# Vision-tower layer on eight cores: shorter arctanh chains and a new order of work in the attention stage

## The chip, the cores and the metric

One Trainium2 chip, eight cores, each with two of the sixteen channels; the cores don't talk to each other. A core has five engines with a queue of instructions each, run in order: TensorE (PE, its weight loads PEld) for matrix products, VectorE (DVE) and GpSimd (POOL) for elementwise work and VectorE for reductions, ScalarE (ACT) for functions, SyncE (SP) for queueing DMAs. Engines wait for each other by semaphores. The metric is the device time of the slowest core in microseconds (us).

## The reference

A state-space block makes 512 values per token, then one attention layer and one gated feed-forward layer follow, each with a residual and a layer norm. What matters here:

```python
qkv = einsum('bsd,df->bsf', layernorm(h), W_in)          # 16 channels, 256 tokens, 512 wide
Q, K = rope(Q), rope(K)                                  # 16 heads of 32
probs = softmax(Q @ K.T / sqrt(32)); ctx = probs @ V
h = layernorm(h + ctx @ W_out + h)
...
def _ternary_quant(w):
    s = mean(abs(w))
    return round(tanh(w / (s + EPS))) * arctanh(s)
def _linear_bit(x, w, g):                                # act_quant: 8-bit rows, 127 / max(abs)
    return act_quant(rmsnorm(x, g)) @ ternary_quant(w).T
h = layernorm(h + h + linear_bit(silu(linear_bit(h, w1, g1)) * linear_bit(h, w2, g2), w3, g3))
```

## The kernel before

Three phases follow each other in every engine's queue: the state-space block (to about 90 us), `attention_phase` (L953) and `ffn_phase` (L1886). Nothing plans the order at run time: each engine has a hand-written function `it(c, cur, nxt, nn, prev)` that the loop `run` calls for c = 0, 1, 2, and an instruction that waits holds everything behind it in its queue. In iteration c an engine works on the attention of channel c (`cur`), on the projections of channel c + 1 (`nxt`) and on the output of channel c - 1 (`prev`); as there are two channels, iteration 0 has `cur` and `nxt`, iteration 1 `cur` and `prev`, iteration 2 only the end of `prev`. An opening ahead of the loop makes channel 0's Q, K and V.

One iteration has two halves. In the first, TensorE makes eight groups of scores (L1244), and VectorE takes the row maxima of each (`row_max`, L1501, eight reductions of 128x1024); between them TensorE makes the next channel's Q and K projections, `query_or_key` (12 matmuls each, L351 to L354), which VectorE moves out (`projection.out`, L415). Projections share two PSUM banks in turn. The negated maxima are transposed (L1266), copied to a row and broadcast into Q (L1535, L1537), so that the second scores come out with the maximum taken off. In the second half TensorE makes transposed scores pair by pair (`scores`, L1298), ScalarE their exponentials (`exps`, L1391, two of 128x1024 per group of four heads), and TensorE the context of a group (`context`, L1270): P times V and, for the denominators, a product with ones. In channel 0 the keys of a group are first added in pairs by GpSimd (`sum_keys`, L1103, two additions per group), and the product with ones runs over the sums; in the last channel (`direct`, L1063) it runs over P itself. VectorE divides (`context_out`, L1508), ScalarE copies the high half of the result to fp16 (`ctx_high`), GpSimd subtracts for the low half (`context_low`), and TensorE multiplies with W_out (`output`, or `last_outputs` for channel 1).

Around this the engines do the next channel's rotation (`rotate`: tokens 0 to 127 on GpSimd, 128 to 255 on VectorE), its high parts (`high`, `high_again`, ScalarE), low parts (`low_parts`), stacks of Q and K (TensorE) with their copies (`stack_out`, ScalarE), values, and the feed-forward weights: a weight's absolute values are summed in four quarters (`sum_abs`, L161, ScalarE), summed over partitions (TensorE), inverted (`invert`, VectorE), put through tanh (`squash`, L188, ScalarE) and rounded (`round`, L195, VectorE). w3 has w2's slot: the load of a quarter of w3 is queued on SP as soon as VectorE has rounded that quarter of w2. The arctanh of each weight's mean is one chain on GpSimd of one-column instructions (`Arctanh`, L1829): a start, three halvings (`halve`, 15 links) and a series (16 links), each link waiting for the one before.

At the end of channel 1 the feed-forward layer begins: gains times the normalised rows (`first_gains`, L1657, GpSimd; `gains`, L1642), sums of squares (ScalarE), maxima (`largest`, VectorE), a power (`power`, GpSimd), scales (VectorE), quantisation (`quantise`, ScalarE, with `quantise_second` on VectorE), and transposes (`inputs`, TensorE). A dummy Silu (L1445) makes ScalarE load its function table ahead of the hidden layer. The last norm of channel 1 needs GpSimd's power (L1820) too, behind the third arctanh chain. In `ffn_phase` four tiles of 128 tokens follow, each with four chunks of two products (L2024), Silu (L2063), product (`value`, L2146) and so on; this phase is not changed.

## Time and profile before

| | |
|---|---|
| median of 3 runs | 276.37 us (276.28 to 277.92) |
| the profiled execution | 276.73 us |
| its span, slowest core (core 5) | 274.8 us (cores: 268.2 to 274.8) |
| busy, share of the span: PE, DVE, ACT, POOL | 68, 78, 67, 68% |
| chain that ended last, by engine | POOL 37%, PE 20%, DVE 16%, issue 14%, ACT 7%, DMA 3% |

The profile is of the slowest core of one execution. Times count from the span's start. In rows by time, "x2" behind a form means that so many like instructions stand together, the second number is the time from the first start to the last end, and the bracket tells how long the engine stood idle before them and which instruction of which engine ended that. The chain is followed back from the last instruction, at each step to what released it. In the table of a stretch the engines stand in the order PE, PEld, DVE, ACT, POOL, with the number of instructions, then TensorE's granted clock as a share of 2.4 GHz.

### The profile page before, as it was taken

The numbers are of one execution on the slowest core, as the hardware profiler recorded it, in microseconds if no ns is written. First come the engines' busy times: TensorE is split into PE (matmuls) and PEld (weight loads), VectorE is DVE, ScalarE is ACT, GpSimd is POOL, SyncE is SP. The second block draws the span as 40 slices with busy tenths as digits, with TensorE's granted clock in tenths as the row PEclk, the third lists the DMA queues.
The fourth block names the chain that finished last, engine by engine and source line by source line (L and its number), as shares of the span: only waits on it lengthen the run. The fifth ranks groups of instructions, "written<-read, shape, count | busy, mean of one in ns | idle before, by whom it ended". The sixth has DMA issues, their size and how long they took to land.

```text
span 274.8 us, 5424 instructions; the slowest of 8 cores (268.2 to 274.8 us)
## 1 busy us (share of the span) xinstructions
PE 187.5 (68%) x2062; PEld 100.5 (37%) x2062; DVE 213.5 (78%) x365; ACT 184.4 (67%) x261; POOL 187.3 (68%) x333
## 2 busy tenths in 40 slices
PE   0198138453538986799849999286778387979871
PEld 0043007332434445445423655043434133444430
DVE  3799996996895885849996788934895479798983
ACT  2797776589775399648865697873544299787730
POOL 2598997999992087773859977788527686663600
PEclk9999757799575997959975999759599989999999
DMA  6997340422661997000008754000000000001011
GB/s 118 291 348 290 137 172 10 153 79 79 130 256 49 340 303 249 2 0 0 0 10 281 237 162 156 0 2 0 2 1 0 0 1 2 0 0 42 0 47 68
DMA packets 8665, 27.61 MB, mean 100 GB/s; under 512 B 1712, under 2 KB 1712, under 8 KB 7472
## 3 DMA queue, kind: packets, MB, share of 16 engines
q1 hardware_dynamic: 8640, 27.27, 30.8%
q8 instruction: 16, 0.26, 0.4%
q14 instruction: 9, 0.07, 0.1%
HBM read 23.86 MB, written 1.05 MB: 91 GB/s over the span
## 4 chain that ended last, share of the span: by engine, by line
POOL 37%; PE 20%; DVE 16%; issue 14%; ACT 7%; DMA 3%; SPq 1%; POOLq 0%; DVEq 0%; ACTq 0%
POOL w_chunk L1109 3%; DMA attn_ln<-L_attn_ln_b 3%; PE ps L351 3%; PE ps L2013 3%; PE ps L352 2%; PE ps L354 2%; PE ps L641 2%; POOL PT L1967 2%; POOL wi_lo L1648 2%; PE ps L2024 2%; POOL w L799 2%; POOL first_of_third L801 1%; PE ps L1181 1%; PE ps L1284 1%; POOL CT_lo L1101 1%
## 5 line engine op out<-in xcount | busy, mean ns | idle before, releaser
L2024 PE MATMUL ps<-w,wi_hi 128*128 128x512 f16 x128 | 30.6, 392 | 5.3 <-DVE PT L2146 4.5
L188 ACT ACTIVATE slot<-slot,w_inv 128x2048 f32<-128x2048 f32 x12 | 23.4, 1994 | 9.6 <-DVE w_inv L183 9.0
L641 PE MATMUL ps<-w 128*32 128x32 f32 x512 | 13.8, 227 | 21.3 <-DVE w L905 8.9
L1967 POOL TENSOR_TENSOR PT<-PT,wi_hi 128x512 f32<-128x512 f32 x15 | 19.2, 1288 | 9.8 <-ACT QT L2044 5.1
L641 PEld LDWEIGHTS ps<-w 128*32 128x32 f32 x512 | 12.5, 139 | 25.3 <-DVE w L905 16.3
L2024 PEld LDWEIGHTS ps<-w,wi_hi 128*128 128x128 f16 x128 | 12.3, 100 | 21.8 <-DVE PT L2146 5.9
L351 PE MATMUL ps<-wi_hi,xT_hi 128*128 128x512 f16 x48 | 20.2, 422 | 0.0
L352 PE MATMUL ps<-wi_lo,xT_hi 128*128 128x512 f16 x48 | 20.2, 421 | 0.0
L1397 ACT ACTIVATE PT<-ps 128x1024 f32<-128x1024 f32 x16 | 15.5, 1020 | 6.5 <-PE ps L1305 6.5
L1504 DVE TENSOR_REDUCE mneg<-ps 128x4 f16<-128x1024 f32 x16 | 18.9, 1215 | 0.2 <-PE ps L1244 0.2
L1515 DVE RECIPROCAL cf<-ps 128x256 f32<-128x256 f32 x8 | 14.0, 1751 | 3.3 <-PE ps L1294 2.3
L263 PE MATMUL ps<-slot,lnb_b 128*128 128x512 f32 x24 | 12.4, 681 | 6.0 <-DMA slot<-L_attn_W_in 6.0
L799 POOL TENSOR_TENSOR w<-ga,f_re 128x768 f32<-128x768 f32 x8 | 15.5, 1934 | 0.8 <-DVE ga L531 0.7
L1109 POOL TENSOR_TENSOR w_chunk<-PT 128x512 f32<-128x512 f32 x8 | 13.5, 1712 | 3.3 <-ACT PT L1397 3.3
L1305 PE MATMUL ps<-QT,KT 112*128 112x256 f16 x64 | 12.0, 345 | 5.4 <-ACT PT L1397 3.7
L1284 PE MATMUL ps<-PT,V 128*32 128x256 f32 x128 | 12.5, 525 | 4.3 <-DVE cf L1517 4.3
L2063 ACT ACTIVATE KT<-ps,f_d 128x512 f32<-128x512 f32 x16 | 10.8, 680 | 6.8 <-PE ps L2024 6.8
L1244 PE MATMUL ps<-KT,QT 96*128 96x256 f16 x64 | 9.8, 291 | 6.5 <-DVE mneg L1504 6.0
L354 PE MATMUL ps<-wi_hi,xT_lo 128*128 128x512 f16 x48 | 13.3, 403 | 0.0
L195 DVE TENSOR_SCALAR w<-slot 128x2048 f16<-128x2048 f32 x8 | 12.8, 1618 | 0.0
L2146 DVE TENSOR_TENSOR PT<-ps,KT 128x512 f32<-128x512 f32 x16 | 10.9, 684 | 2.3 <-PE ps L2024 1.4
L609 PE MATMUL ps<-ga,mats 128*128 128x512 f32 x8 | 6.0, 846 | 9.3 <-DVE ga L531 6.9
(308 smaller groups left out, 630.2 us busy)
## 6 DMA issues: line engine op xcount, KB each, us to landing
slot<-L_ffn_w SPq DMA_DIRECT2D x12, 1024.0 KB, 8.2
w_chunk<-L_ffn_w SPq DMA_DIRECT2D x8, 512.0 KB, 4.4
slot<-L_attn_W_in SPq DMA_DIRECT2D x4, 768.0 KB, 11.5
f_re<-w SPq DMA_DIRECT2D x4, 288.0 KB, 2.8
f_im<-w SPq DMA_DIRECT2D x4, 288.0 KB, 3.4
slot<-L_attn_W_out SPq DMA_DIRECT2D x1, 1024.0 KB, 17.0
wi_hi<-L_ffn_g SPq DMA_DIRECT2D x1, 1024.0 KB, 7.4
out<-X SPq DMA_DIRECT2D x4, 256.0 KB, 2.0
```

The costliest lines, as they stand in the source:

```text
L188: act.activation(self.piece(i), self.piece(i), ACT.Tanh, scale=self.inv[:, w:w + 1]).then_inc(self.squashed, 1)
L351: pe.matmul(out, ah(k), bh(k), start=(k == 0), stop=False)
L352: pe.matmul(out, ah(k), bl(k), start=False, stop=False)
L354: ins = pe.matmul(out, al(k), bh(k), start=False, stop=(k == KD - 1))
L641: ins = pe.matmul(ps[QUADRANT * e:QUADRANT * (e + 1), bank, col + lo:col + NY * NB], r1[:, b, hh].rearrange("p u v -> p (u v)"), src[:, hh ...
L799: tt(t1[:, b, :, 1:], ga[:, h, :].unsqueeze(2).to_broadcast(tshape), f_re[:, h, Y].unsqueeze(3).to_broadcast(tshape), ALU.mult).then_inc(s ...
L1109: pool.tensor_tensor(psum_ring[y % 4], PT[:, y % 4, :, 0, :], PT[:, y % 4, :, 1, :], ALU.add).then_inc(a_sum, 1)
L1284: pe.matmul(out[h][:, 0:S], V[:, kt, hh * DH:(hh + 1) * DH], PT[:, (hh // 2) % 4, hh % 2, kt, :], start=(kt == 0), stop=(kt == 1), skip_gr ...
L1397: act.activation(PT[:, y % 4].rearrange("p h k q -> p h (k q)"), ps[:, PAIRS[pr], :], ACT.Exp, scale=SCALE).then_inc(a_exp, 1)
L1504: dve.tensor_reduce(mneg[:, j % 2, 4 * (j // 2):4 * (j // 2) + 4], ps[:, PAIRS[j % 2], :].rearrange("p b (h k) -> p (b h) k", h=2), AX.X, ...
L1967: pool.tensor_tensor(u3[:, cols], v[:, cols], g3[:, cols], ALU.mult).then_inc(K["f_u3"], 1)
L2024: ins = pe.matmul(ps[:, 2 * i + j % 2, :], qT[:, t, i, k, :], wT[:, k, 512 * j:512 * j + 512], start=(k == 0), stop=(k == KD - 1))
```

## The change

- **Arctanh.** Pairs of links become one `tensor_scalar` with a per-partition scalar operand: a halving has 11 links instead of 15, the series 10 instead of 16. The third chain's three halvings stand together ahead of GpSimd's two powers; its series stays behind the last low part.
- **w2's sums.** The first quarter's `sum_abs` moves from the opening into iteration 0, so that four stand there together; TensorE's sum over partitions and VectorE's inversion move from behind score group 3 to behind group 5. Two of w2's four tanh move back into the second half, and the fourth rounding behind the fourth `context_out`.
- **Channel 0, projections.** The next Q/K products stand behind score groups 1, 3, 5 and 7 instead of 3, 5, 7 and the transposes; VectorE moves the first three out behind maxima 1, 3 and 5.
- **Channel 0, exponentials.** Group 1's exponentials stand ahead of the second tokens' high parts.
- **Denominators.** In channel 0 groups 0 and 3 take them directly from P; GpSimd adds keys for groups 1 and 2 only, which then need no wait for a free ring slot.
- **Channel 1.** The first gains go from GpSimd to VectorE, behind the normalisation. The quantised tile's transposes stand ahead of all output products. The dummy Silu stands behind the last `ctx_high`, and the second tile's scales behind the last `context_out`.

```diff
-    def direct(c):
-        return c == B - 1
+    SUMMED = (1, 2)
+    def direct(c, g):
+        return c == B - 1 or g not in SUMMED
...
                 for y in (2 * g, 2 * g + 1):
                     pool.wait_ge(a_exp, 8 * c + y + 1)
-                    if g >= 2 or prev:
-                        pool.wait_ge(a_pv, 4 * c + g - 1)
...
             if c == 1:
                 front.arctanh.start(pool, third)
-                front.arctanh.halve(pool, third)
-                for t in range(TT):
-                    front.first_gains(pool, t, t)
+                for _ in range(Arctanh.HALVINGS):
+                    front.arctanh.halve(pool, third)
                 front.power(pool, 0)
                 front.power(pool, 1)
-            if cur and not direct(c):
-                sum_keys(0)
+            if cur and not direct(c, 1):
                 sum_keys(1)
                 sum_keys(2)
             if cur:
                 context_low(0)
-            if cur and not direct(c):
-                sum_keys(3)
...
-                if nxt and j in (3, 5, 7):
-                    projection.query_or_key(pe, r.of("E", j // 2 - 1), j // 2 - 1)
-                if c == 0 and j == 3:
+                if nxt and j in (1, 3, 5, 7):
+                    projection.query_or_key(pe, r.of("E", j // 2), j // 2)
+                if c == 0 and j == 5:
                     weights.sum_partitions(pe, 1)
...
-            if nxt:
-                projection.query_or_key(pe, r.of("E", 3), 3)
...
-                    pe.wait_ge(a_sum, 8 * c + 2 * g + 2)
+                    pe.wait_ge(a_sum, 2 * SUMMED.index(g) + 2)
...
-                last_outputs(last_outputs_in, c, (0, 1))
                 front.inputs(pe, 0, 3)
-                last_outputs(last_outputs_in, c, (2,))
+                last_outputs(last_outputs_in, c, (0, 1, 2))
...
-        weights.sum_abs(act, 1, 0)
...
             if c == 0:
-                for i in range(1, weights.QUARTERS):
+                for i in range(weights.QUARTERS):
                     weights.sum_abs(act, 1, i)
-                for i in range(weights.QUARTERS):
-                    weights.squash(act, 1, i)
+                weights.squash(act, 1, 0)
+                weights.squash(act, 1, 1)
...
                 high_again(c, 0)
-                high(c, 1)
             if cur:
                 exps(1)
+            if nxt:
+                high(c, 1)
...
                 ctx_high(0)
+            if c == 0:
+                weights.squash(act, 1, 2)
+            if cur:
                 exps(3)
                 ctx_high(1)
             if c == 1:
                 front.quantise(act, 0)
+            if c == 0:
+                weights.squash(act, 1, 3)
...
-                act.activation(front.set_in[:], front.set_in[:], ACT.Silu).then_inc(front.K["f_table"], 1)
...
                 ctx_high(3)
             if c == 1:
+                act.activation(front.set_in[:], front.set_in[:], ACT.Silu).then_inc(front.K["f_table"], 1)
                 front.quantise(act, 1, (0,))
...
-                if nxt and j in (3, 5):
-                    projection.out(dve, r.of("E", j // 2 - 1), j // 2 - 1)
-                    if j == 3:
-                        weights.invert(dve, 1)
+                if nxt and j in (1, 3, 5):
+                    projection.out(dve, r.of("E", j // 2), j // 2)
+                if c == 0 and j == 5:
+                    weights.invert(dve, 1)
...
-                projection.out(dve, r.of("E", 2), 2)
                 projection.out(dve, r.of("E", 3), 3)
...
                 norm.normalise(dve, c - 1)
+                dve.wait_ge(norm.out, TT * c)
             if c == 1:
+                for t in range(TT):
+                    front.first_gains(dve, t, t)
                 weights.round(dve, 2, 0)
...
                 weights.round(dve, 1, 2)
-                weights.round(dve, 1, 3)
...
                 context_out(2)
-            if c == 1:
-                front.scales(dve, 1, 1)
-                front.factor(dve, 1)
...
                 context_out(3)
+            if c == 0:
+                weights.round(dve, 1, 3)
             if c == 1:
+                front.scales(dve, 1, 1)
+                front.factor(dve, 1)
                 weights.round(dve, 2, 1)
+                front.quantise_second(dve, 1)
                 weights.round(dve, 2, 2)
-                front.quantise_second(dve, 1)
...
-        L(tt(rest, s, s, ALU.mult))
-        L(ts(rest, rest, -1.0, 1.0, ALU.mult, ALU.add))
-        L(ts(rest, rest, 1e-30, None, ALU.max))
+        L(ts(rest, s, s, -1.0, ALU.mult, ALU.mult))
+        L(ts(rest, rest, 1.0, 1e-30, ALU.add, ALU.max))
         L(tt(root, rest, half, ALU.pow))
-        L(tt(x, root, root, ALU.mult))
-        L(tt(x, x, rest, ALU.mult))
+        L(ts(x, root, root, rest, ALU.mult, ALU.mult))
         L(ts(x, x, -0.5, 1.5, ALU.mult, ALU.add))
-        L(tt(root, root, x, ALU.mult))
-        L(tt(root, root, rest, ALU.mult))
+        L(ts(root, root, x, rest, ALU.mult, ALU.mult))
         L(ts(root, root, 1.0, 1.0, ALU.mult, ALU.add))
         L(tt(rest, root, one, ALU.pow))
-        L(tt(x, rest, root, ALU.mult))
-        L(ts(x, x, -1.0, 2.0, ALU.mult, ALU.add))
-        L(tt(rest, rest, x, ALU.mult))
-        L(tt(s, s, rest, ALU.mult))
+        L(ts(x, root, rest, -1.0, ALU.mult, ALU.mult))
+        L(ts(x, x, 2.0, rest, ALU.add, ALU.mult))
+        L(ts(s, s, x, 1.0, ALU.mult, ALU.mult))
...
         for k in (11, 9, 7, 5, 3, 1):
-            L(tt(sum_, sum_, square, ALU.mult))
-            L(ts(sum_, sum_, 1.0, 1.0 / k, ALU.mult, ALU.add))
+            L(ts(sum_, sum_, square, 1.0 / k, ALU.mult, ALU.add))
```

## Rows read from the trace of the kernel before

**Rows 1.** Chain of waits, 95 to 222 us: start, length, what

```profile
100.54 1.90 ACT w L161 x2
...
121.87 1.71 PE ps L354 x4
...
126.39 0.86 PE ps L354 x4
...
204.39 1.28 ACT L1445
```

**Rows 2.** VectorE by time, 115 to 124: start, length, instruction [idle before <-releaser]

```profile
115.02 4.70 DVE L1504 TENSOR_REDUCE mneg<-ps 128x4 f16<-128x1024 f32 x4
123.61 0.75 DVE L415 SCALAR_TENSOR_TENSOR qk<-ps,unq,qkv_bias 128x512 f32<-128x512 f32 x1 [3.90 <-PE ps L354]
```

**Rows 3.** A stretch: length, busy us per engine, granted clock, DMA share, GB/s

```profile
118.00:124.00 6.00, 6.00 (x21) 2.76 (x19) 2.10 (x3) 1.94 (x3) 4.04 (x21) 0.53 0.00 0
```

**Rows 4.** TensorE in order of time, 133 to 138 us

```profile
133.46 1.04 PE L1305 MATMUL ps<-QT,KT 112*128 112x256 f16 x8
...
136.63 1.07 PE L1284 MATMUL ps<-PT,V 128*32 128x256 f32 x16
```

**Rows 5.** ScalarE in order of time, 125 to 154 us

```profile
125.04 7.68 ACT L188 ACTIVATE slot<-slot,w_inv 128x2048 f32<-128x2048 f32 x4 [5.09 <-DVE w_inv L183]
...
139.70 0.62 ACT L1352 CAST qs<-qk 128x512 f16<-128x512 f32 x1 [2.64 <-DVE qk L1055]
...
140.75 1.93 ACT L1397 ACTIVATE PT<-ps 128x1024 f32<-128x1024 f32 x2
...
152.11 1.92 ACT L1369 COPY QT<-ps 96x1024 f16<-96x1024 f16 x2 [1.48 <-PE ps L1181]
```

**Rows 6.** GpSimd in order of time, 149 to 163 us

```profile
149.50 3.49 POOL L1109 TENSOR_TENSOR w_chunk<-PT 128x512 f32<-128x512 f32 x2 [0.16 <-ACT PT L1397]
...
157.70 0.20 POOL L1856 TENSOR_TENSOR arctanh<-arctanh 128x1 f32<-128x1 f32 x1
...
162.57 0.67 POOL L1101 TENSOR_TENSOR CT_lo<-cf,CT_hi 128x256 f16<-128x256 f32 x1
```

**Rows 7.** VectorE in order of time, 139 to 163 us

```profile
139.59 1.75 DVE L1515 RECIPROCAL cf<-ps 128x256 f32<-128x256 f32 x1
...
141.71 3.42 DVE L195 TENSOR_SCALAR w<-slot 128x2048 f16<-128x2048 f32 x2
...
162.71 2.34 DVE L1504 TENSOR_REDUCE mneg<-ps 128x4 f16<-128x1024 f32 x2
```

**Rows 8.** VectorE in order of time, 178 to 217 us

```profile
178.01 1.23 DVE L1537 COPY QT<-mrow 16x4096 f16<-16x4096 f16 x1
...
188.12 1.22 DVE L1704 TENSOR_REDUCE f_amaxb<-wi_lo 128x2 f32<-128x1024 f32 x1 [6.70 <-POOL wi_lo L1648]
...
216.91 1.93 DVE L1825 TENSOR_SCALAR X<-qkv_bias,mv,rs 128x512 f32<-128x512 f32 x2 [5.10 <-POOL rs L1820]
```

**Rows 9.** TensorE in order of time, 194 to 220 us

```profile
194.25 1.93 PE L1284 MATMUL ps<-PT,V 128*32 128x256 f32 x16 [4.34 <-DVE cf L1517]
...
208.31 3.62 PE L2024 MATMUL ps<-w,wi_hi 128*128 128x512 f16 x16
...
219.49 6.11 PE L2024 MATMUL ps<-w,wi_hi 128*128 128x512 f16 x20 [4.53 <-DVE PT L2146]
```

**Rows 10.** GpSimd in order of time, 172 to 180 us

```profile
172.90 0.19 POOL L1877 TENSOR_TENSOR arctanh<-arctanh 128x1 f32<-128x1 f32 x1
...
177.31 0.70 POOL L1820 TENSOR_TENSOR rs<-ve,minus_half 128x2 f32<-128x2 f32 x1
...
179.96 1.50 POOL L1858 TENSOR_SCALAR arctanh<-arctanh 128x1 f32<-128x1 f32 x1
```

**Rows 11.** GpSimd in order of time, 26 us

```profile
26.10 0.37 POOL L508 TENSOR_SCALAR qk<-qk,small 128x128 f32<-128x128 f32 x1
```

**Rows 12.** DMA issues: line, engine, count, KB each, median us to landing

```profile
slot<-L_ffn_w SPq DMA_DIRECT2D x12, 1024.0 KB, 8.2
```

More of the change, by code:

```diff
@@ L1145, in it @@
                 low_parts(pool, c, 1)
-            if c == 1:
-                front.arctanh.halve(pool, third)
             if cur:
@@ L1157, in it @@
             if c == 1:
-                front.arctanh.halve(pool, third)
                 front.arctanh.series(pool, third)
@@ L1285, in context @@
                                   start=(kt == 0), stop=(kt == 1), skip_group_check=True)
-                if direct(c):
+                if direct(c, g):
                     for kt in range(2):
@@ L1566, in it @@
                 context_out(2)
-            if c == 1:
-                front.scales(dve, 1, 1)
-                front.factor(dve, 1)
             if nn:
```

7 lines of the change are left out of this document (3 added, 4 removed).

## The prediction

> **What bounds the kernel now.** I read the spans of the cores first (268 to 275 us: every core does the same work, the slowest sets the time), then the chain of work that ended last, then each engine in order of time between 98 and 222 us, where all of the change lies. Before and after that stretch the work is untouched and moves as a block. The chain there runs from engine to engine; it is made of waits, and no engine is full. Six places matter.
>
> (a) In the opening ScalarE does a 1.90 us sum over w2 at 100.54 while the transposed Q/K stand ready [rows 1]. (b) In channel 0's row maxima VectorE stands 3.90 us before the first Q/K result at 123.61, because TensorE begins that product only after the fourth score group, and then at 1.2 GHz, the lower of its two levels (granted clock 0.53 from 118 to 124 [rows 3]): 1.71 us for four matmuls, where 0.86 is taken later [rows 1, 2]. Exponentials can start at 133.46 [rows 4]. (c) The third and fourth exponentials (140.75) stand in ScalarE's queue behind high parts that wait 2.64 us for VectorE's rotation [rows 5]; the later contexts wait for GpSimd's eight key sums, the last pair taking 3.49 us [rows 6]. Channel 1's first maximum comes at 162.71 [rows 7]. (d) In channel 1 VectorE waits 6.70 us for GpSimd's gains, which stand behind a halving; its first context division comes behind that, and TensorE waits 4.34 us [rows 8, 9]. (e) A 1.28 us table load stands before the last high part [rows 1]. (f) The third arctanh chain delays GpSimd's power, so VectorE waits 5.10 us at 216.91 and TensorE 4.53 us at 219.49 [rows 8, 9].
>
> **The change part by part.** All times are on the profiled execution's own scale (276.73 us, its span 274.8 and 1.9 around it).
>
> *Opening.* The w2 sum leaves ScalarE's queue; the Q stack copies behind it follow at once, and ScalarE is the engine everything there waits for: **-1.9** (bounds -1.4, if the statistics for the next normalisation, which GpSimd finishes late, become the wait; -2.3, if TensorE also keeps its higher clock). The sum is done later, four in a row from 112, over by 119.5; TensorE asks for them only behind its third Q/K product, about 122, so they are covered. Uncovered, one sum is 1.9.
>
> *Arctanh.* A halving falls from 15 links to 11, the series from 16 to 10. Fifteen links took 4.87 us (157.70 to 162.57 [rows 6]), the series 4.41 (172.90 to 177.31 [rows 10]), so a plain link is 0.275 and a halving becomes 3.75, a series 2.75. Six links of a halving (two of them twice) and six of the series now read an operand as a per-partition scalar. The one such GpSimd row is 0.37 us for 128 columns [rows 11], against 0.20 for a plain one-column link [rows 6]; bounds for one column are +0 and +0.18 per link. I take +0, as that row has 128 columns to stream.
>
> *Channel 0, maxima.* Q/K products now follow score groups 1, 3, 5, 7. With the -1.9, the first maximum starts at 113.1 (115.02 before [rows 2]) and the first product, which needs half of the operand that the maximum waits behind, at 112.5; TensorE has just worked, so I take the higher clock: 2.6 us, done 115.15, before the second maximum ends. VectorE then runs through: eight maxima of 1.17 (9.4), three projections of 0.75 (2.3), the inversion (0.65), short waits (0.6), the last transposes, the row copy and the broadcast into Q (1.9, with the broadcast at 1.23 [rows 8]); exponentials may start at 127.9 instead of 133.46, of which 1.9 was counted: **-3.6** (bounds -1.3, with the first product at the lower clock; -4.5). GpSimd's rotation, which waited for the second projection, starts at 119.3; its first chain, two halvings and a series behind the deviations at 107.6, is over at 117.8, with 1.5 to spare.
>
> *Channel 0, exponentials.* The third and fourth no longer wait for the rotation; key sums fall from eight to four; groups 0 and 3 get eight more TensorE matmuls each instead. Behind these, ScalarE is the fullest: eight exponentials at 0.93 (7.5), eight high parts and copies at 0.53 (4.2), two tanh at 1.92 (3.9: the two moved in here; the other two stay in front and end at 127.5 [rows 5]), four context copies (1.5), seven stack copies at 0.92 (6.4): 23.5 us, from 127.5 to 151. GpSimd's four sums (1.3 to 2.2 each) end about 139, VectorE's divisions (2.1 each [rows 7]) keep ahead, and TensorE's values come in between. Then the last stack and VectorE's copy: channel 1's first maximum at 152.0. That is 24.1 us behind the start of the exponentials, against 29.25: **-5.1** (bounds -6 and -0.5; the latter if TensorE falls to its lower clock, where 16 context matmuls take 1.93 instead of 1.07 [rows 4, 9], and the direct denominators double that).
>
> *Channel 1, maxima.* Two things are late next. The output product waits for the last low part, behind a halving on GpSimd: begun about 148.4, it ends with the low part (0.67 [rows 6]) at 153.1 to 153.9, where TensorE could start at 152.5: +1.1. The last w3 quarter is loaded only when its slot is rounded, now behind the fourth context; the load is queued on SP about 151 and lands in at most 8.2 us [rows 12]; the four sums end at 159 to 161, VectorE asks about 161.5. Together **+1.3** (bounds 0 and +2.5): the broadcast ends at 169.8 instead of 179.24.
>
> *Channel 1, exponentials.* VectorE now makes the gains itself: behind the normalisation (1.0) four instructions of 0.7 (a like one from PSUM takes 0.75 [rows 2]), the rounding (at most the 1.71 of [rows 7], 1.2 without GpSimd), two reductions of 1.22 [rows 8] and the division (2.1): 9.5 us behind the broadcast, at 179.3, where it was 14.9. The second division ends at 181.5. The third context follows without the gap, at the higher clock (1.07 for 1.93, twice): 2 more. GpSimd does three halvings in a row (11.3) before the powers. In the trace of before such links stretched to 1.50 us beside VectorE's broadcast, normalisation and rounding [rows 10], 2.4 in all; with the gains I take 3.9. Begun at 165.1, behind the deviation, they give the powers at 180.8 and 181.3, and VectorE asks at 181.5: just covered. Scales to 183, quantise (two of 0.76) to 184.5, transposes to 185.1, eighteen output matmuls at 0.215 to 189.0; by then the last low part is there (third and fourth division to 187.4, high and low part to 188.7), and six more matmuls end at 190.4. The table load, now behind the last high part, lies beside them. That is 20.6 us behind the broadcast, against 29.1 (208.31 [rows 9]): **-8.5** (bounds -5 and -9.5).
>
> By the Trainium skill (ScalarE: Activation LUTs, What ACT_TABLE_LOAD costs) a switch takes 1283 ns of load and about 1380 ns of drain; the trace has 1.28 for the load and the next work right behind it, so I keep 1.28; by the page the sum would be 1.4 lower.
>
> *Hidden layer, first tile.* The series is done at 191.4, before VectorE has its statistics (194.6), so power and normalisation follow at once; the fourth value half, for which TensorE waited at 219.49, starts at 197.2: 6.8 us behind the output products, against 11.2: **-4.3** (bounds -3 and -5). From there on nothing is changed.
>
> Not everything runs back to back as written. For TensorE's lower clock in part of channel 0's second half (four sets of 16 context matmuls at 0.87 more) I add **+3.5**.
>
> **Sum:** -1.9 - 3.6 - 5.1 + 1.3 - 8.5 - 4.3 + 3.5 = -18.6; 276.7 - 18.6 = 258.1. The median of the runs is 0.4 below the profiled execution, so 258.
>
> **Rivals.**
> 1. *Half is given back in channel 0.* TensorE runs its denser second half, and the first Q/K product, at the lower clock: 5 for the former instead of the 3.5 allowed, 2.3 for the latter, and the contexts' lateness costs ScalarE's stack copies about 4. For it: the slow stretches in the trace [rows 3, 9]; against it: they stand behind idle time that the change removes. 258 + 8 = 266.
> 2. *GpSimd and VectorE block each other.* If GpSimd stands still through every VectorE instruction with two inputs or a copy in channel 1 (broadcast 1.2, normalisation 1, gains 3, rounding 1.2: 6.4 instead of 3.9), the powers come 1.8 late, and the quantisation, the transposes and now all output products behind them: 260. For it: the 1.50 row [rows 10]; against it: the other links stretched less. The Trainium skill says so (GPSIMD Engine Reference, Specifications): the SBUF interfaces are shared with VectorE, with contention for two-port modes and two SBUF inputs; the gains are of that kind.
> 3. *The scalar operands are dear.* Each GpSimd link that reads a per-partition scalar costs p more. The first chain has 18 of them before the rotation (18p - 1.5 of slack), the halving before the last low part of channel 0 has 6, the third chain 18 before the powers (-0.2): 42p - 1.7. At p = 0.48 the 18.6 are gone; at 0.6 (a link of 0.8) it is 23.5: 258.1 + 23.5 = 282, slower. Against it: 0.37 for 128 columns [rows 11].
> 4. *The chains were not what held it.* If the w3 quarter (8.2 us, at worst behind three others) holds the inversion in channel 1, up to 15 us go, and the time is near 274. For it: the later rounding; against it: the other loads are issued 9 us ahead.
>
> **How the numbers follow.** Forecast 0.60 (251 to 262), rival 1 0.20 (262 to 270), rival 2 0.10 (258 to 263), rival 3 0.05, rival 4 0.05. The good bounds give -27 without the allowance (250), the bad ones -9 (268). The range is 251 to 268; outside it lie the last two rivals and some of the edges, under 2 in 10. About 1% is what a measurement here can tell: faster by more 0.90 (all of the first three), within 1% 0.05 (rival 4 and mild forms of 3), slower 0.05 (rival 3).
>
> **What would show it.** Right: no wait of VectorE ahead of the first projection, and TensorE at its higher clock there; exponentials back to back with ScalarE's copies; first maximum of channel 1 some 9 us earlier; no VectorE wait for gains or for the reciprocal deviation of channel 1; the table load beside the output products; a chain with far less GpSimd. Wrong: GpSimd links above 0.3 us, VectorE waiting in the inversion for the w3 sums or in the scales for the powers, a low granted clock between 128 and 152.

## The result and the profile after

The changed kernel takes 261.18 us (median of 4 runs, 261.01 to 262.09), the kernel before 277.14 in the same session; the ratio is 0.944 (95% interval 0.939 to 0.949). Ratios here leave out executions in a second, slower state (one of 281.52 us of the kernel before), which the medians in us keep. The forecast was 258, with a range of 251 to 268. The profiled execution took 262.09 us, its slowest core (core 0) a span of 260.2; all rows of "after" here are of that core unless another is named.

The chain that ended last, by engine, against POOL 37, PE 20, DVE 16, issue 14, ACT 7, DMA 3% before:

```profile
POOL 32%; PE 18%; DVE 16%; issue 16%; ACT 12%; DMA 3%; SPq 1%; POOLq 0%; DVEq 0%; ACTq 0%
```

VectorE by time, after (start, length, instruction, [idle before <-releaser]):

```profile
114.04 2.34 DVE L1499 TENSOR_REDUCE mneg<-ps 128x4 f16<-128x1024 f32 x2
116.38 0.75 DVE L415 SCALAR_TENSOR_TENSOR qk<-ps,unq,qkv_bias 128x512 f32<-128x512 f32 x1
...
154.65 2.34 DVE L1499 TENSOR_REDUCE mneg<-ps 128x4 f16<-128x1024 f32 x2
160.50 0.75 DVE L1799 SCALAR_TENSOR_TENSOR qkv_bias<-ps,uno,X 128x512 f32<-128x512 f32 x1 [3.51 <-PE ps L354]
...
174.69 1.29 DVE L1646 TENSOR_TENSOR wi_lo<-X,wi_lo 128x512 f32<-128x512 f32 x2
...
188.81 0.34 DVE L1712 TENSOR_SCALAR f_top<-f_amaxb,f_rms 128x1 f32<-128x1 f32 x2 [3.04 <-POOL f_rms L1653]
...
202.28 1.94 DVE L1822 TENSOR_SCALAR X<-qkv_bias,mv,rs 128x512 f32<-128x512 f32 x2 [0.31 <-POOL rs L1817]
```

The 3.90 us ahead of the first projection [rows 2] are gone, so are the 6.70 for GpSimd's gains and nearly all of the 5.10 for the reciprocal deviation [rows 8]. New are 3.51 us for the first output product and 3.04 for GpSimd's power. TensorE's granted clock where [rows 3] had 0.53 (columns as there):

```profile
112.00:118.00 6.00, 5.91 (x39) 3.56 (x38) 5.64 (x7) 5.78 (x7) 4.65 (x15) 1.00 0.01 3
118.00:124.00 6.00, 6.00 (x38) 3.56 (x37) 5.09 (x7) 2.86 (x4) 4.81 (x16) 1.00 0.00 0
```

TensorE by time, after, answering to [rows 4, 9]:

```profile
129.04 1.03 PE L1296 MATMUL ps<-QT,KT 112*128 112x256 f16 x8 [1.74 <-DVE QT L1532]
...
157.70 0.39 PE L351 MATMUL ps<-wo_hi,CT_hi 128*128 128x512 f16 x1 [2.31 <-POOL CT_lo L1103]
...
191.39 0.62 PE L1666 MATMUL ps<-f_ident,wi_lo 128*128 128x128 f16 x8 [3.40 <-ACT wi_lo L1690]
...
197.03 3.62 PE L2016 MATMUL ps<-w,wi_hi 128*128 128x512 f16 x16
...
204.87 1.04 PE L2016 MATMUL ps<-w,wi_hi 128*128 128x512 f16 x4 [0.94 <-DVE PT L2138]
```

The contexts' 4.34 us and the value half's 4.53 are gone; TensorE now waits twice for GpSimd's work, once at 157.70 and, through VectorE's scales and ScalarE's quantisation, at 191.39. GpSimd by time, after, answering to [rows 6, 10]:

```profile
150.50 0.67 POOL L1103 TENSOR_TENSOR CT_lo<-cf,CT_hi 128x256 f16<-128x256 f32 x1 [4.10 <-ACT CT_hi L1391]
...
151.77 1.30 POOL L1854 TENSOR_SCALAR arctanh<-arctanh 128x1 f32<-128x1 f32 x1
...
156.97 0.67 POOL L1103 TENSOR_TENSOR CT_lo<-cf,CT_hi 128x256 f16<-128x256 f32 x1
157.62 0.27 POOL L1853 TENSOR_SCALAR arctanh<-arctanh 128x1 f32<-128x1 f32 x1
...
158.96 0.34 POOL L1857 TENSOR_SCALAR arctanh<-arctanh 128x1 f32<-128x1 f32 x1
159.38 0.19 POOL L1858 TENSOR_SCALAR arctanh<-arctanh 128x1 f32<-128x1 f32 x1
...
162.11 0.26 POOL L1853 TENSOR_SCALAR arctanh<-arctanh 128x1 f32<-128x1 f32 x1
...
176.50 1.87 POOL L1863 TENSOR_SCALAR arctanh<-arctanh 128x1 f32<-128x1 f32 x1
...
188.16 1.07 POOL L1653 TENSOR_TENSOR f_rms<-f_msq,f_halfb 128x1 f32<-128x1 f32 x2
```

This view shows what now bounds core 0. Behind its idle 4.10 us GpSimd works without a gap from the third low part of channel 0 (150.50) to the powers (189.23): one halving, a low part, two halvings, a series, a deviation, three halvings, two powers. VectorE starts its scales right behind it. On this core one engine's queue is 38.7 us of the path. VectorE's wait for the powers is 2.8 to 3.2 us on three of the eight cores and 0.25 to 0.30 on the other five.

**All eight cores.** A single core's stretches depend on when TensorE's clock fell on it. So the experiments are read by medians over the eight cores of each profiled execution: on each core the starts of five rows and the end of one are taken (first Q stack on TensorE; first row maximum; first transposed scores; first maximum of channel 1; end of channel 1's broadcast; first product of the hidden layer; first normalisation behind it), and the differences are listed. "Low 3" and "powers" are the start of channel 0's third low part and the end of the two powers, counted from the first row. What follows the last column takes 57.8 to 58.4 us everywhere, but for two cores of one run.

| us | to max. | to scores | to ch. 1 | to broadcast | to hidden | to norm | low 3 | powers |
|---|---|---|---|---|---|---|---|---|
| before | 15.03 | 16.82 | 29.11 | 16.61 | 28.70 | 8.55 | 55.5 | 91.0 |
| after | 12.96 | 15.00 | 25.61 | 20.67 | 21.37 | 5.25 | 49.4 | 88.2 |
| forecast of the difference | -1.9 | -3.6 | -1.6 | +1.3 | -8.5 | -4.3 | | |
| measured difference | -2.1 | -1.8 | -3.5 | +4.1 | -7.3 | -3.3 | | |

(-1.6 is -5.1 with the 3.5 allowed for the clock.) The third low part came 6.1 us earlier, the powers only 2.8. The measured differences add up to -13.9, the forecast ones to -18.6; the time, which the slowest core decides, fell by some 15.5.

### The profile page after: what moved, and what is told of

It is laid out like the page before. It is cut to its first block, busy times and chain, and to the rows that moved or that the text cites. A ratio compares the mean times of both kernels' runs of the same rounds, so it can differ in the third digit from the quotient of the medians.

```text
span 260.2 us, 5393 instructions; the slowest of 8 cores (256.7 to 260.2 us)
## 1 busy us (share of the span) xinstructions
PE 183.7 (71%) x2078; PEld 99.3 (38%) x2078; DVE 213.0 (82%) x369; ACT 184.0 (71%) x261; POOL 177.2 (68%) x271
## 4 chain that ended last, share of the span: by engine, by line
POOL 32%; PE 18%; DVE 16%; issue 16%; ACT 12%; DMA 3%; SPq 1%; POOLq 0%; DVEq 0%; ACTq 0%
PE ps L2005 3%; DMA attn_ln<-L_attn_ln_b 3%; PE ps L351 2%; PE ps L641 2%; PE ps L352 2%; ACT slot L188 2%; PE ps L354 2%; POOL CT_lo L1103 2%; PE ps L609 2%; POOL PT L1959 1%; POOL arctanh L1862 1%; DVE cf L1510 1%; POOL w_chunk L1109 1%; POOL arctanh L1856 1%; POOL arctanh L1863 1%
## 5 line engine op out<-in xcount | busy, mean ns | idle before, releaser
L351 PE MATMUL ps<-wi_hi,xT_hi 128*128 128x512 f16 x48 | 19.2, 400 | 0.1
L352 PE MATMUL ps<-wi_lo,xT_hi 128*128 128x512 f16 x48 | 19.2, 400 | 0.0
L1386 ACT ACTIVATE PT<-ps 128x1024 f32<-128x1024 f32 x16 | 15.5, 1022 | 5.1 <-PE ps L1296 5.1
L263 PE MATMUL ps<-slot,lnb_b 128*128 128x512 f32 x24 | 13.3, 722 | 6.4 <-DMA slot<-L_attn_W_in 6.4
L799 POOL TENSOR_TENSOR w<-ga,f_re 128x768 f32<-128x768 f32 x8 | 13.9, 1742 | 0.8 <-DVE ga L531 0.7
L1296 PE MATMUL ps<-QT,KT 112*128 112x256 f16 x64 | 10.5, 315 | 4.6 <-DVE QT L1532 3.4
L609 PE MATMUL ps<-ga,mats 128*128 128x512 f32 x8 | 7.4, 1027 | 7.8 <-DVE ga L531 5.5
L354 PE MATMUL ps<-wi_hi,xT_lo 128*128 128x512 f16 x48 | 12.6, 386 | 0.0
L1103 POOL TENSOR_TENSOR CT_lo<-cf,CT_hi 128x256 f16<-128x256 f32 x8 | 7.3, 915 | 7.8 <-ACT CT_hi L1391 7.7
L195 DVE TENSOR_SCALAR w<-slot 128x2048 f16<-128x2048 f32 x8 | 12.0, 1504 | 0.0
L1060 POOL TENSOR_TENSOR qs<-qk,qs 128x512 f16<-128x512 f32 x3 | 3.7, 1222 | 11.9 <-ACT qs L1342 11.9
## 6 DMA issues: line engine op xcount, KB each, us to landing
slot<-L_attn_W_in SPq DMA_DIRECT2D x4, 768.0 KB, 12.2
```

The lines of the kernel that those rows point to most:

```text
L263: ins = pe.matmul(self.ps[:, 2 + n, :], self.lnb_b[:, k, :], self.wi[:, k, n * D:(n + 1) * D], start=(k == 0), stop=(k == KD - 1))
L351: pe.matmul(out, ah(k), bh(k), start=(k == 0), stop=False)
L352: pe.matmul(out, ah(k), bl(k), start=False, stop=False)
L354: ins = pe.matmul(out, al(k), bh(k), start=False, stop=(k == KD - 1))
L799: tt(t1[:, b, :, 1:], ga[:, h, :].unsqueeze(2).to_broadcast(tshape), f_re[:, h, Y].unsqueeze(3).to_broadcast(tshape), ALU.mult).then_inc(s ...
L1386: act.activation(PT[:, y % 4].rearrange("p h k q -> p h (k q)"), ps[:, PAIRS[pr], :], ACT.Exp, scale=SCALE).then_inc(a_exp, 1)
```

## The experiments

Diffs are against the changed kernel. "c" is the changed kernel again, run with the second group. The three groups ran on three chips; ratios are to the kernel before on the same chip.

| run | us | ratio (95%) | to max. | to scores | to ch. 1 | to broadcast | to hidden | to norm | low 3 | powers |
|---|---|---|---|---|---|---|---|---|---|---|
| u1 | 269.0 | 0.964 (0.959, 0.969) | 16.36 | 17.59 | 27.06 | 18.92 | 22.04 | 5.25 | 55.7 | 94.4 |
| u2 | 267.0 | 0.958 (0.953, 0.963) | 14.22 | 19.11 | 26.24 | 18.91 | 22.04 | 5.25 | 54.0 | 92.6 |
| u3 | 267.0 | 0.959 (0.953, 0.964) | 14.21 | 17.60 | 26.72 | 19.98 | 21.70 | 5.25 | 53.5 | 92.2 |
| u4 | 273.3 | 0.976 (0.968, 0.984) | 14.19 | 17.59 | 27.84 | 19.29 | 26.03 | 3.95 | 54.0 | 95.6 |
| c | 262.1 | 0.946 (0.943, 0.948) | 13.52 | 15.00 | 25.91 | 20.67 | 21.35 | 5.25 | 50.1 | 88.6 |
| u5 | 267.5 | 0.966 (0.963, 0.970) | 13.50 | 15.00 | 25.25 | 20.68 | 27.44 | 3.81 | 49.7 | 91.9 |
| n1 | 261.3 | 0.942 (0.938, 0.946) | 13.05 | 15.00 | 25.34 | 20.69 | 22.15 | 4.23 | 49.5 | 82.2 |
| n2 | 257.7 | 0.930 (0.927, 0.932) | 13.06 | 14.99 | 25.35 | 16.52 | 22.40 | 4.23 | 50.2 | 78.0 |
| n3 | 258.5 | 0.931 (0.925, 0.937) | 12.97 | 15.00 | 25.57 | 16.53 | 21.27 | 5.45 | 49.9 | 79.2 |
| u6 | 263.1 | 0.947 (0.941, 0.953) | 12.97 | 15.00 | 25.92 | 18.49 | 23.42 | 5.24 | 49.3 | 87.8 |
| u8 | 263.3 | 0.949 (0.943, 0.954) | 12.97 | 15.00 | 28.04 | 17.79 | 25.03 | 3.81 | 50.7 | 89.4 |
| u9 | 261.4 | 0.942 (0.937, 0.947) | 12.97 | 17.31 | 25.80 | 16.72 | 25.02 | 3.81 | 49.8 | 88.3 |

On the first group's chip TensorE was granted less throughout (mean 0.79 to 0.82 in nearly all profiled cores), so its rows are compared among themselves.

**c, the changed kernel again.** 

> The changed kernel itself, as the measure for the others on this chip, on which the four kernels with one edit undone all showed 14.2 us or more to the first maximum and 17.6 or more from there to the transposed scores. Theory (these two stretches are longer because TensorE's granted clock is lower on this chip, 0.80 to 0.82 in the mean against 0.87, and not because of the edits undone): the same 14.2 and 17.6 here, and a ratio to the kernel before of 0.944, some 263.5 us. Rival (each undone edit costs what its run showed above 261.2): 12.96 and 15.0 here, and 261.2 us.

The run came on another chip than the first group's, so it could not repeat that group's 14.2 and 17.6 there. It shows the short stretches of the first session (13.52 and 15.00), the time of the rival (262.1, where it asked 261.2) and a ratio of 0.946, which fits both. That the long stretches belong to the first chip is shown by the late products, which ran on two chips: 14.22 and 19.11 there (u2), 12.97 and 17.31 on the third (u9).

**u1, the first w2 sum in the opening again,** behind the last tanh over w1.

```diff
+        weights.sum_abs(act, 1, 0)
...
-                for i in range(weights.QUARTERS):
+                for i in range(1, weights.QUARTERS):
                     weights.sum_abs(act, 1, i)
```

> The changed kernel with one edit undone: the first quarter's sum over w2 stands in ScalarE's opening again. Theory (the sum is on the path there, and covered where it now stands): the stretch from the opening's stacks to the first row maximum grows from 12.96 us to about 14.9, and nothing behind it changes: 261.2 + 1.9 = 263.1 us. Rival (GpSimd's statistics and first chain would have held the first maximum anyway): the stretch stays within 0.5 us of 12.96 and the time within 1 us of 261.2.

16.36 us to the first maximum where its neighbours have 14.2, and 2.0 us in the time: the theory's size, on a base that the chip raised.

**u2 and u9, late Q/K products, on two chips.**

```diff
-                if nxt and j in (1, 3, 5, 7):
-                    projection.query_or_key(pe, r.of("E", j // 2), j // 2)
+                if nxt and j in (3, 5, 7):
+                    projection.query_or_key(pe, r.of("E", j // 2 - 1), j // 2 - 1)
...
+            if nxt:
+                projection.query_or_key(pe, r.of("E", 3), 3)
...
```

> The changed kernel with one edit undone: the next Q/K products stand behind score groups 3, 5 and 7 and behind the transposes, VectorE moves them out behind maxima 3 and 5 and behind the broadcast. Theory (VectorE's wait for a late and slow product was worth 3.4 us in this stretch): a wait of 2.5 to 4 us of VectorE ahead of the first projection with its product at the lower clock, the transposed scores start 18.4 instead of 15.0 us behind the first maximum: 261.2 + 3.4 = 264.6 us; up to 2 more if the rotation, which follows the later projections, becomes late for the high parts: 266.5. Rival (GpSimd's first chain, which ends at 122.2 before the rotation, gives the pace of channel 0 in both orders): the gain is given back by the high parts and the time stays within 1 us of 261.2.

> The kernel with late Q/K products a second time, since its first run was on a chip where its neighbours too had the lower clock in that stage (17.6 us there, 19.1 with the late products). Stages are medians over the eight cores. Theory (the edit is worth the difference of the kernels before and after, 16.8 to 18.4 against 15.0): where the others of this call show 15.0 us from the first maximum to the transposed scores, this one shows 16.8 to 18.4, and 1.8 to 3.4 us more in the time. Rival (at the higher clock the late products cost little, and the gain of that stretch came from the covered opening): under 16 us.

In u9 the stretch is 17.31 instead of 15.00, as the theory wants, VectorE waits again ahead of the first projection, and the time is that of the changed kernel all the same: 261.4, ratio 0.942 against 0.946. (u2 is no slower than u3 either.) Core 0 of u9, VectorE and GpSimd:

```profile
118.77 0.75 DVE L415 SCALAR_TENSOR_TENSOR qk<-ps,unq,qkv_bias 128x512 f32<-128x512 f32 x1 [2.72 <-PE ps L354]
...
148.30 0.67 POOL L1103 TENSOR_TENSOR CT_lo<-cf,CT_hi 128x256 f16<-128x256 f32 x1 [3.19 <-ACT CT_hi L1393]
...
185.92 1.07 POOL L1656 TENSOR_TENSOR f_rms<-f_msq,f_halfb 128x1 f32<-128x1 f32 x2
```

and core 0 of c, GpSimd:

```profile
148.61 0.67 POOL L1103 TENSOR_TENSOR CT_lo<-cf,CT_hi 128x256 f16<-128x256 f32 x1 [4.09 <-ACT CT_hi L1391]
...
185.92 1.07 POOL L1653 TENSOR_TENSOR f_rms<-f_msq,f_halfb 128x1 f32<-128x1 f32 x2
```

The exponentials start 2.3 us later, yet GpSimd's third low part and its powers come at the same time (low 3 at 49.8 against 50.1, powers 88.3 against 88.6), and on core 0 VectorE begins its scales at 186.57 in both, after a wait of 2.21 us in u9 and of 0.23 in c. Channel 1's maxima start 2.5 us later on core 0, counted from the first row, and the stretch behind them is 4 us shorter, since TensorE (on seven of eight cores) no longer stands and waits for the last low part.

**u3, u6 and u8, channel 0's exponentials.** u3 sends all groups through GpSimd's sums, u6 puts the high parts first, u8 does both.

```diff
-    SUMMED = (1, 2)
+    SUMMED = (0, 1, 2, 3)
...
```

```diff
+            if nxt:
+                high(c, 1)
             if cur:
                 exps(1)
-            if nxt:
-                high(c, 1)
```

> The changed kernel with one edit undone: in channel 0 all four groups take their denominators from GpSimd's key sums (eight additions instead of four, and 16 TensorE matmuls fewer). Theory (GpSimd's sums held the later contexts): each pair of sums takes 2.5 to 3.5 us, so GpSimd has some 6 us more between 130 and 150, the last context waits for the last pair, and channel 1's first maximum comes 27.5 to 29 us behind the transposed scores instead of 25.6: 263 to 264.5 us. Rival (TensorE at its lower clock is the bound there, and the direct denominators, twice as dear at that clock, cost what the sums save): the stretch stays at 25.6 us or gets shorter, 260 to 261.5 us.

> The changed kernel with one edit undone: the second tokens' high parts stand ahead of the second group's exponentials in channel 0 again. Stages are medians over the eight cores. Theory (the high parts wait for VectorE's rotation, and the exponentials behind them are what channel 0's second half waits for): ScalarE waits 1.5 to 2.5 us there, and channel 1's first maximum comes 27 to 28 us behind the transposed scores instead of 25.3 to 25.9; 1.5 to 2.5 us slower than the changed kernel. Rival (ScalarE has idle time later in that half, 0.85 us and more at several places, which takes the delay up): within 0.7 us.

> Two edits undone together: all four groups through GpSimd's key sums, and the high parts first. Stages are medians over the eight cores; the changed kernel's stretch from the transposed scores to channel 1's first maximum is 25.3 to 25.9 us, the kernel before's 29.1. Theory (either edit alone leaves the other engine as the limit, so undoing one showed little, 26.7 with all sums; the two only pay together): 28.3 to 29.1 us. Rival (they are independent, and the rest of the 3.5 us came from the start of the stage): the sum of the two single results, under 28 us.

u3 shows 26.72, between the 26.24 and 27.06 of u2 and u1 on its chip, and the time of u2: it stands nearer to its rival. u6 shows 25.92, its rival's stretch; ScalarE waits only 0.69 us for the rotation (2.64 before [rows 5]). Its time, 263.1, is 1.7 above u9's on the same chip, but its ratio of 0.947 (0.941 to 0.953) cannot be told from c's 0.946, so whether the edit costs nothing or up to 2 us stays open. u8 shows 28.04, 2.1 us more than u6, just under what its theory asked and over its rival's limit: each edit covers for the other. But its time is 263.3, a ratio of 0.949 against 0.946, within what is measured: the powers come 0.8 us later and not 2.

**u4, long links in the new order** (the old `halve` and `series`).

```diff
...
-            L(ts(sum_, sum_, square, 1.0 / k, ALU.mult, ALU.add))
+            L(tt(sum_, sum_, square, ALU.mult))
+            L(ts(sum_, sum_, 1.0, 1.0 / k, ALU.mult, ALU.add))
```

> The changed kernel with the old links of the arctanh chains (a halving of 15 links, a series of 16) in the new order. A halving measured 4.49 us in the changed kernel and 4.87 in the old one, the series 3.26 and 4.41. Theory (GpSimd's chains set the pace of channel 1): the last low part of channel 0 0.4 us later, the reciprocal deviation 0.4 + 0.8 + 1.2 = 2.3 later, the powers behind three more halvings 3.5 later, the third series another 1.2 in front of the last power: 261.2 + 3.5 to 4.6 = 264.7 to 265.8 us. Rival (the links lie beside waits for VectorE and the saving is hidden): within 1 us of 261.2, and VectorE's wait in the scales stays at 3 us.

From the third low part to the powers it takes 41.6 us, its neighbours 38.8 to 39.0: some 2.8 more. To the normalisation it is 3.4 to 3.8 behind u2 and u3, which is the theory's size. The time, 273.3, is 6.3 above u2 and u3, more than the theory asked, and its ratio alone decides little: on two cores of the profiled execution the part that nothing changed took 61.8 and 62.7 us instead of 57.9, with a lower clock (0.81 from 220 to 260 us on cores 2 and 3, 1.00 on the others), and why there was not settled. The one execution in which no core's mean clock was under 0.79 took 270.15, 3.2 above them.

**u5, the gains on GpSimd again.**

```diff
                 front.arctanh.start(pool, third)
-                for _ in range(Arctanh.HALVINGS):
-                    front.arctanh.halve(pool, third)
+                front.arctanh.halve(pool, third)
+                for t in range(TT):
+                    front.first_gains(pool, t, t)
+                front.arctanh.halve(pool, third)
+                front.arctanh.halve(pool, third)
...
```

> The changed kernel with one edit undone: the first gains are GpSimd's again, behind the third chain's first halving; the two halvings and the powers follow. Theory (each of the four gains takes 1.25 us on GpSimd, all of it ahead of the powers, and VectorE has room for them): the first largest waits some 3 us for the gains, the powers end 1.5 to 3 us later than in the changed kernel, since 5 us are added and the stretched links beside VectorE's gains are some 2.5 shorter: 1.5 to 3 us above the changed kernel. Rival (GpSimd's links beside VectorE's gains stand still for as long as GpSimd would have worked on the gains itself): the powers end within 1 us of the changed kernel's and the time is within 0.7 us of it.

GpSimd and VectorE of core 0:

```profile
177.32 2.52 POOL L1645 TENSOR_TENSOR wi_lo<-X,wi_lo 128x512 f32<-128x512 f32 x2
179.78 2.52 POOL L1645 TENSOR_TENSOR qs<-X,wi_lo 128x512 f32<-128x512 f32 x2
...
191.24 1.07 POOL L1652 TENSOR_TENSOR f_rms<-f_msq,f_halfb 128x1 f32<-128x1 f32 x2
...
191.90 0.33 DVE L1712 TENSOR_SCALAR f_top<-f_amaxb,f_rms 128x1 f32<-128x1 f32 x2 [3.92 <-POOL f_rms L1652]
```

The time rises by 5.4 us, more than the theory's 1.5 to 3; the rival falls. That this is near the gains' 5.04 is chance. On core 0 the third chain without the gains, from its start to the end of the powers, takes 16.9 us here (170.34 to 192.31, less 5.04) and 18.2 in c (168.77 to 186.99): VectorE's gains stretched GpSimd's links by 1.3 us, a quarter of what they cost on GpSimd. So the powers end 3.75 us later behind the broadcast (17.30 against 13.55). Most of the rest arises behind them: TensorE, which has stood 4.35 us by 194.47, runs the first output products at its lower level (0.63 us each, 0.38 later), and between the powers and the hidden layer its granted clock is 0.66 to 0.82 on all eight cores, where c has 1.00 on six.

**n1, powers behind the first halving.**

```diff
-                for _ in range(Arctanh.HALVINGS):
-                    front.arctanh.halve(pool, third)
+                front.arctanh.halve(pool, third)
                 front.power(pool, 0)
                 front.power(pool, 1)
+                front.arctanh.halve(pool, third)
...
                 context_low(1)
+            if c == 1:
+                front.arctanh.halve(pool, third)
```

> The changed kernel with GpSimd's two powers behind the third chain's first halving instead of behind its third; the second halving follows the powers, the third stands behind the second low part. Theory (the powers behind three halvings hold VectorE's scales, and with them the quantisation, the transposes and all output products): the powers end near 179 instead of 189.2, VectorE's wait of 3.04 us in the scales goes, the output products end 3.0 us earlier (2 to 4): 3 us below the changed kernel. Rival (the second division and the quantisation would be late anyway, or TensorE's clock sets this stage): less than 1 us below it.

The powers come 6 us earlier and the time moves by 0.7: the rival's number. Core 4, GpSimd and TensorE:

```profile
176.89 0.55 POOL L1655 TENSOR_TENSOR f_rms<-f_msq,f_halfb 128x1 f32<-128x1 f32 x1 [5.00 <-DVE f_msq L1705]
...
189.81 0.39 PE L1220 MATMUL ps<-wo_hi,CT_hi 128*128 128x512 f16 x1 [0.70 <-POOL CT_lo L1103]
```

Two things account for it. The displaced halving now stands before the third low part of channel 1, for which the output products wait. And the first output product of channel 0 was as late as before (the stretch to the broadcast is 20.69): in c that lateness had already delayed VectorE, so that on core 0 it waits 0.23 us for the powers and not the 3.04 of core 0 of after. Two waits for one GpSimd queue stood in for each other.

**n2, both chains.** As n1, and in channel 0:

```diff
-            if cur:
-                context_low(2)
             if c == 0:
                 front.arctanh.start(pool, second)
                 front.arctanh.halve(pool, second)
+            if cur:
+                context_low(2)
             if cur:
                 context_low(3)
```

> As the kernel with early powers, and the second chain's start and first halving ahead of channel 0's third low part, in GpSimd's idle 4.1 us, instead of between the third and the last. Theory (the halving of 5.7 us in front of the last low part holds the first output product, 2.31 us of TensorE's wait): that wait goes, the broadcast of channel 1 ends some 2 us earlier (1 to 2.5), and the time is 4 to 5.5 us below the changed kernel, 1 to 2.5 below the kernel with early powers. Rival (VectorE's row maxima or the sums over w3 set that stage): the product starts earlier but the broadcast doesn't, and the time equals that of the kernel with early powers within 0.7 us.

4.4 us below c: 257.7, ratio 0.930 with an interval that lies wholly below the changed kernel's. Core 2, GpSimd and TensorE, and the chain by engine:

```profile
146.25 0.19 POOL L1850 TENSOR_SCALAR arctanh<-w_mean 128x1 f32<-128x1 f32 x1
...
151.02 0.67 POOL L1103 TENSOR_TENSOR CT_lo<-cf,CT_hi 128x256 f16<-128x256 f32 x1
152.50 0.93 POOL L1103 TENSOR_TENSOR CT_lo<-cf,CT_hi 128x256 f16<-128x256 f32 x1 [0.81 <-ACT CT_hi L1393]
...
155.11 0.38 PE L351 MATMUL ps<-wo_hi,CT_hi 128*128 128x512 f16 x1
```

```profile
PE 29%; DVE 26%; POOL 16%; issue 13%; ACT 12%; DMA 2%; POOLq 0%; SPq 0%; DVEq 0%; ACTq 0%
```

The halving fills GpSimd's idle time, the first output product follows the score groups without a wait, the stretch to the broadcast falls from 20.67 to 16.52 (4.15, more than the theory's 1 to 2.5), and GpSimd's share of the chain halves. The extra is the clock: in c TensorE stood 2.30 us ahead of that product on every core, and on six of eight it fell to its lower level, on two while it stood and on four about 1 us after it resumed; in n2 the clock there is 1.00 on all eight. Core 1 of after:

```profile
155.07 0.39 PE L351 MATMUL ps<-wo_hi,CT_hi 128*128 128x512 f16 x1 [2.30 <-POOL CT_lo L1103]
...
156.88 0.63 PE L352 MATMUL ps<-wo_lo,CT_hi 128*128 128x512 f16 x1
157.31 1.91 PE L354 MATMUL ps<-wo_hi,CT_lo 128*128 128x512 f16 x4
```

**n3, two halvings, then the powers.** Against n2:

```diff
                 front.arctanh.halve(pool, third)
+                front.arctanh.halve(pool, third)
                 front.power(pool, 0)
                 front.power(pool, 1)
                 front.arctanh.halve(pool, third)
...
                 context_low(1)
-            if c == 1:
-                front.arctanh.halve(pool, third)
```

> As the kernel with both chains moved, but GpSimd does two of the third chain's halvings ahead of the powers, where it stood idle for 5.0 us, and the third right behind them, so that no halving stands between low parts. Stages are medians over the eight cores. Theory (in the two kernels with early powers the third halving held the third low part, and with it the output products by 0.7 us and more; two halvings fit ahead of the powers): broadcast of channel 1 again 16.5 us behind its first maximum, the hidden layer 20.5 to 21.5 behind that instead of 22.4, no wait of VectorE in the scales: 0.7 to 1.5 us below the kernel with both chains moved, ratio 0.924 to 0.927. Rival (the second halving, beside VectorE's gains, is stretched until the powers are late again): a wait of 1 us or more in the scales, and the time equals or exceeds that kernel's.

The stretch to the hidden layer is 21.27, as the theory says, and VectorE no longer waits in the scales, so the rival's wait did not come. But the next stretch is 5.45 instead of 4.23, and the time equals n2's (0.931 and 0.930, intervals overlap), so the theory's gain did not come either. Core 3, the slowest, VectorE and GpSimd:

```profile
185.92 1.76 DVE L1511 RECIPROCAL cf<-ps 128x256 f32<-128x256 f32 x1 [2.38 <-POOL CT_lo L1103]
...
185.21 1.30 POOL L1103 TENSOR_TENSOR CT_lo<-cf,CT_hi 128x256 f16<-128x256 f32 x2
```

On three cores VectorE's third division waits 0.8 to 2.4 us for GpSimd's first low part, which now stands behind the third halving; GpSimd has 28% of the slowest core's chain again, n2 16%. On the other five VectorE's own queue sets the pace: from the first tile's scales to the norm's statistics it stands still for at most 0.15 us at a time, and the first normalisation waits 0.31 or 0.32 us for a power that itself waits for those statistics, as it does in n2.

## Why the prediction came out as it did

The direction and the range held, and the forecast missed by 3.2 us (258 against 261.2). That it came so near is in part luck: by the medians two terms gave 2.1 us more than forecast and four gave 6.8 less. Three of the signs that it had named for being wrong came: links above 0.3 us, VectorE's wait in the scales for the powers, and a lowered clock (0.82 from 128 to 134 us on core 0).

- *Opening, -1.9:* -2.1 measured, and u1 gives 2.0 back.
- *Channel 0, maxima, -3.6:* the waits went and the clock stayed up as written, and the new stretch is 15.0 us where 14.8 was forecast, but a median over the cores gives a gain of 1.8 only; the 18.44 us of the row's core stood on two of eight, the others had 15.4 to 17.1. More important, u9 shows that in the new kernel this step is worth nothing in the time.
- *Channel 0, exponentials, -5.1 and 3.5 back:* -3.5 net, more than the -1.6 forecast. ScalarE is not back to back: it waits 0.85 us at 136.34 and 144.18, and context 0 runs at the lower clock (1.94 for 16 matmuls at 132.46), which is what the allowance was for. Of its causes the two that could be undone only pay together (u8).
- *Channel 1, maxima, +1.3:* **this is the step that failed.** It had the right mechanism, the output product behind a halving, and mis-sized it: +1.1 for the lateness, where TensorE waited 2.31 us and on five of eight cores lost another 1.7 to 2.8 at the lower clock; +4.1 in the median. n2 takes all of it away. The 8.2 us for the load of w3's last quarter was read as an upper bound, but is the row's median; the load took 7.7 us, ScalarE waited 1.2 for it, and the inversion (165.55) waited for nothing, so the second half of that term was 0.
- *Arctanh, +0 per scalar operand:* the second mis-sized term, and a cause of the first. A link with one per-partition scalar takes 0.26 us, with two 0.34, a plain one 0.19. A halving takes 4.49 us (157.62 to 162.11), where 3.75 was forecast from 4.87; a series 3.26, where 2.75 was forecast. The price lay inside the bound of +0.18; the choice of its lower end was wrong. Four places of this sum stand in one queue: halving, low part, two halvings and series, three halvings.
- *Channel 1, exponentials, -8.5:* -7.3. VectorE's gains end as forecast (first division 9.5 us behind the broadcast). The powers, forecast just in time, were 3.04 us late on core 0: to the end of the first power the chain took 18.2 us instead of 15.7, and it began 3.1 us ahead of the broadcast's end, behind the second chain, where 4.7 was forecast. The stretching beside VectorE was as forecast (three halvings in 17.3 us, where three unhindered ones take 13.5: 3.8 against 3.9); the price of the links was not. On the five cores where the broadcast itself came later, the powers are only 0.25 to 0.30 us late. u5 shows what this step rests on: the gains off GpSimd are worth 5.4 us, the largest single part that a run shows, 3.75 of it in GpSimd's chain. The table load lies beside the output products (194.70).
- *First hidden tile, -4.3:* -3.3; VectorE waits 0.31 us for the power, which had itself waited 0.95 for VectorE's statistics.

Of the rivals, 4 fell (the inversion did not wait), 1 fell (channel 0 gave back nothing). Of 2 the late powers came, but not its cause: u5 measures 1.3 us of stretch from the gains, where the forecast had 1.5 in its sum and the rival 2.5 on top. The Trainium skill (GPSIMD Engine Reference, Specifications) says that GpSimd shares its SBUF interfaces with VectorE, with contention beside VectorE's instructions in a two-port mode or with two inputs from SBUF. The trace agrees for two inputs: beside the first gain a link of 0.19 us took 0.65 (174.78). Beside the rounding, which reads one tensor, a link of 0.24 took 1.30 (151.77); in which mode it ran no run shows. 3 is not dear enough to lose, but its mild form has the size of what the sum lacked: 42p - 1.7 with p between 0.07 and 0.15 is 1.2 to 4.6 us. No run splits that by place, and its part ahead of the rotation falls where u9 shows slack.

What the step-by-step sum could not see is that savings ahead of GpSimd's queue do not add up. From the third low part to the powers the kernel before takes 35.5 us and the changed one 38.7: the change took the first gains and some links out of that queue and put two more halvings in ahead of the powers. Making the products late again, or undoing the high parts and the sums together, moved the powers by less than 1 us: it changed mainly the slack in front of that queue.

What is shown by runs is the opening (2.0, u1), the gains (5.4, u5) and the links (about 3, u4), some 10 of the 15.5 us as far as single edits add up, and the two waits that are left (n1, n2). No run undoes the transposes ahead of the output products, the place of the dummy Silu, the second tile's scales or the order of w2's tanh and rounding by itself; what they give is argued from the rows alone.

## What to carry to other kernels

When several terms of a sum end in one in-order queue, follow that queue as one line through all stages, and ask at its end what each term is still worth; stage by stage the same wait can be counted twice (n1). Look for the queue's idle time ahead of the urgent instruction before making its other work shorter: moving one halving of 4.5 us into 4.1 us of idle time gave more (4.2 us in its stretch, of which some 1.75 came from the clock that then stayed up) than all shorter links (2.8 between low part and powers). And read a stage on all cores, since one core's clock can double a term.

## What the runs showed of the hardware

- A one-column GpSimd `tensor_scalar` costs 0.07 to 0.08 us more with each per-partition scalar operand (0.19, 0.26, 0.34 us), beside a gap of about 0.1 to the next link that waits for it.
- VectorE suffers from GpSimd as well: a rounding of 128x2048 takes 1.22 us beside one-column links (151.81), and two take 4.05 beside GpSimd's 128x512 key sums and a low part (137.97).
- On one chip TensorE's granted clock was 0.81, between its two levels, in each of three stretches of 6 us on core 0 of u3 (112 to 130 us), and matmuls took 0.44 us that take 0.38 at 1.00; the stages to the first maximum and to the transposed scores were 1.3 and 2.6 us longer there than in after.
- The same stand of 2.3 us ended differently on the cores of after: TensorE's clock fell to the lower level 1.2 us after it resumed on cores 1, 3 and 6, while it still stood on cores 4 and 7, and only 11.6 to 12.2 us later, behind other waits, on cores 0, 2 and 5.
